# Orders of attention work by tables for even and odd steps, and expert loads in other steps

### Which function is being tuned?

```python
x = L0_attn_x                                  # (8, 512, 128) f32, normalised to xn
# attention: 16 heads of 8 columns, each mapped to a latent of 32
q_lat, k_lat, v_lat = q @ q2l_w.T + q2l_b, k @ kv2l_w.T + kv2l_b, v @ kv2l_w.T + kv2l_b
q_lat = q_lat * cos + _rotate_half(q_lat) * sin          # the same for k_lat
q_for_k = q_lat @ wqk_w.T + wqk_b
att = jnp.einsum('bhql,bhkl->bhqk', q_for_k, k_lat) * L ** (-0.5)
att = softmax(jnp.where(causal, att, -jnp.inf))
y_lat = jnp.einsum('bhqk,bhkl->bhql', att, v_lat)
y = (y_lat @ l2o_w.T + l2o_b).transpose(0, 2, 1, 3).reshape(B, T, C) @ cproj_w.T + cproj_b
# experts: shared swiglu, and one of 7 (top 1 of the sigmoid router) for each token
out = x + y + 0.5 / total_weight * shared_out + switched / total_weight
```

### What was edited?

Every engine's order within a step is now given by tables, one entry for even and one for odd steps. TENSOR_ORDER names the sixteen score products of a step, S by query for step n+2 and T by key for step n; the other tables name the place of each other piece of work, before the product of that number on TensorE and before the pass of that number on the other engines. Expert weights are loaded in steps 56 to 61, one expert a step but for step 60 with two, each with a semaphore of its own on which VectorE's split of that expert waits. Two loads of sorted rows go from steps 49 and 50 to steps 40 and 44.

```diff
@@ -49,6 +49,17 @@
 MASKED = -3.0e38
 SCALE = float(L) ** -0.5
 FIRST, LAST = -7, STEPS + 4
+W13_AT = {56: (0, 1), 57: (1, 2), 58: (2, 3), 59: (3, 4), 60: (4, 6), 61: (6, 7)}
+W13_PART = {e: k for k, es in enumerate(W13_AT.values()) for e in range(*es)}
+TENSOR_ORDER = ('SSTSTTTSSTSTSTST', 'SSSTTTSTSTTSSSTT')
+MAX_T_AT, PROJECT_AT, YT_AT, LATENT_AT, SUMS_AT, OUT_AT = ((4, 3), ((6, 16), (4, 16)), (8, 14), (12, 13),
+                                                           (1, 9), (6, 5))
+VALUES_AT = {(0, 5): ((2, True, False),),
+             (0, 8): ((3, False, False),),
+             (1, 2): ((0, False, False),),
+             (1, 5): ((1, False, True),)}
+MAX_LOW_AT, OUT_ADD_AT, ROPE_AT, SUMS_USED_AT = (2, 2), (3, 3), ((5, 8), (2, 8)), 5
+MAX_HIGH_AT, Y_COPY_AT, YT_COPY_AT, HIGH_K_AT, HIGH_Q_AT = (1, 0), (1, 6), 4, ((4, 6), (3, 3)), (6, 6)
...
-            WORK = {(0, -1): (add_q, 1, 1), (0, 1): (low_k, 1, 1), (1, 1): (add_k, 0, 0), (1, 2): (low_q, 1, 0),
-                    (2, -1): (low_q, 1, 1), (2, 0): (add_k, 0, 1), (3, -1): (add_q, 0, 0), (3, 2): (low_k, 0, 0)}
+            WORK = {(0, 0): (add_q, 1, 1),
+                    (0, 1): (low_k, 1, 1),
+                    (1, -1): (low_q, 1, 0),
+                    (1, 2): (add_k, 0, 0),
+                    (1, 3): (low_q, 1, 1),
+                    (2, 0): (add_k, 0, 1),
+                    (3, -1): (add_q, 0, 0),
+                    (3, 0): (low_k, 0, 0)}
...
-                act.dma_start(w13[:, es, :], d["w13"][:, es, :]).then_inc(w13_in, 16)
-
-            ROWS_AT, W13_AT, W2_AT = {49: 3, 50: 4, 51: 0, 53: 1, 55: 2}, {57: (0, 2), 58: (2, 4), 59: (4, 6), 60: (6, 7)}, 62
+                act.dma_start(w13[:, es, :], d["w13"][:, es, :]).then_inc(w13_in[W13_PART[es.start]], 16)
+
+            ROWS_AT, W2_AT = {40: 3, 44: 4, 51: 0, 53: 1, 55: 2}, 62
...
-                    if 0 <= n < STEPS:
+                for i in range(9):
+                    m = n + 1
+                    if i == MAX_HIGH_AT[n % 2] and 0 <= m < STEPS:
+                        act.wait_ge(mxT_ready, m + 1)
+                        if m >= 2:
+                            act.wait_ge(mx_in[m % 2], 32 * (m // 2))
...
+                    if (n % 2, i) == Y_COPY_AT and pair is not None:
...
+                    if i == YT_COPY_AT and pair is not None:
...
+                        if part == 3 and i == HIGH_K_AT[n % 2][f] and live(G):
+                            high_k(G, f)
...
+                    if wG is not None and i == HIGH_Q_AT[0]:
...
+                    if i < 8 and 0 <= n < STEPS:
...
-                    if i == 0 and 0 <= m < STEPS:
...
-                    if i == 7 and n % 2 == 1 and pair is not None:
...
+            def scores(m, i):
+
+                b = i % 2
+                q = QT - 1 - key_tile(b, i // 2)
+                w = max(P * (q + 1), 2 * P)
+                k = 8 * m + i
+                if i == 0:
+                    pe.wait_ge(filled[m % SLOTS], 48 * (m // SLOTS + 1))
+                if k >= SBANKS:
+                    pe.wait_ge(s_max, k - SBANKS + 1)
+                nc.tensor.matmul(S[k % SBANKS][:, 0:w], KQ[0:KROWS, 1, m % SLOTS, T * b + P * q:T * b + P * (q + 1)],
+                                 KQ[0:KROWS, 0, m % SLOTS, T * b:T * b + w], start=True, stop=True).then_inc(s_ready, 1)
+
+            def scores_by_key(n, i):
+
+                b = i % 2
+                j = key_tile(b, i // 2)
+                q0 = min(P * j, T - 2 * P)
+                k = 8 * n + i
+                if k == 0:
+                    pe.wait_ge(ones_set, 1)
+                if i == 0:
+                    pe.wait_ge(mx_in[n % 2], 32 * (n // 2 + 1))
+                if k >= 2:
+                    pe.wait_ge(exp_done, k - 1)
+                nc.tensor.matmul(ST[b][:, 0:T - q0], KQ[0:SROWS, 0, n % SLOTS, T * b + P * j:T * b + P * (j + 1)],
+                                 KQ[0:SROWS, 1, n % SLOTS, T * b + q0:T * (b + 1)], start=True, stop=True
+                                 ).then_inc(st_ready, 1)
...
-                for slot in range(QT):
-                    if 0 <= n + 2 < STEPS:
...
+                kinds = TENSOR_ORDER[n % 2]
+                for at in range(len(kinds) + 1):
                     m = n + 1
-                    if slot == 0 and 0 <= m < STEPS:
+                    if at == MAX_T_AT[n % 2] and 0 <= m < STEPS:
                         pe.wait_ge(s_max, 8 * m + 8)
                         m_free()
                         nc.tensor.transpose(MXT, mx[:, m % 2, :], ident).then_inc(mxT_ready, 1)
                         issued["mx"] += 1
...
-                    if slot in (1, 3) and live(G):
-                        project(G, part, (1, 3).index(slot))
+                    for ab in range(2):
+                        if at == PROJECT_AT[n % 2][ab] and live(G):
+                            project(G, part, ab)
                     pair, f = turn_part(n)
-                    if slot == 1 and pair is not None:
+                    if at == YT_AT[n % 2] and pair is not None:
...
-                    if slot == 2 and wG is not None:
+                    if at == LATENT_AT[n % 2] and wG is not None:
...
-                    if slot == 1 and pair is not None:
+                    if (n % 2, at) == SUMS_AT and pair is not None:
...
-                    if slot == 3 and pair is not None:
+                    if at == OUT_AT[n % 2] and pair is not None:
...
-                    if (n % 2, slot) == (0, 1) and pair is not None:
-                        value_round(pair, 2, True, False)
-                    if (n % 2, slot) == (0, 3) and pair is not None:
-                        value_round(pair, 3, False, False)
-                    if (n % 2, slot) == (1, 0) and pair is not None:
-                        value_round(pair, 1, False, False)
-                    if (n % 2, slot) == (1, 2) and pair is not None:
-                        value_round(pair, 0, False, True)
+                    if (n % 2, at) in VALUES_AT and pair is not None:
+                        for j, first, final in VALUES_AT[n % 2, at]:
+                            value_round(pair, j, first, final)
+                    if at < len(kinds):
+                        i = kinds[:at].count(kinds[at])
+                        if kinds[at] == "S" and 0 <= n + 2 < STEPS:
+                            scores(n + 2, i)
+                        if kinds[at] == "T" and 0 <= n < STEPS:
+                            scores_by_key(n, i)
...
-                    dve.wait_ge(w13_in, 16 * 4)
                     for m in range(STEPS - HG, STEPS):
                         dve.wait_ge(filled[m % SLOTS], 48 * (m // SLOTS + 1))
+                dve.wait_ge(w13_in[W13_PART[e]], 16)
...
-                for i in range(8):
+                for i in range(9):
...
+                    if i == MAX_LOW_AT[n % 2] and 0 <= m < STEPS:
...
+                    if i == OUT_ADD_AT[n % 2] and pair is not None:
...
+                        if i == ROPE_AT[n % 2][ab] and live(G):
...
+                    if i == SUMS_USED_AT and pair is not None:
...
+                    if i < 8 and 0 <= n + 2 < STEPS:
```

More of the change, by code:

```diff
@@ L953, in attention @@
     xres_in = sem("xres_in")
-    mixed_out, w13_in, w2_in = sem("mixed_out"), sem("w13_in"), sem("w2_in")
+    mixed_out, w2_in = sem("mixed_out"), sem("w2_in")
+    w13_in = [sem(f"w13_in{k}") for k in range(len(W13_AT))]
     xs_in = [sem(f"xs_in{i}") for i in range(XL)]
@@ L1173, in _ @@
                 wG, wf = latent_product(n)
-                for i in range(8):
-                    if 0 <= n < STEPS:
+                for i in range(9):
[4 more added lines that the diff above has]
+                            act.wait_ge(mx_in[m % 2], 32 * (m // 2))
+                        nc.scalar.copy(mxT[:, m % 2, 0, :], MXT).then_inc(mxT_high, 1)
+                    pair = values_of(n)
+                    if (n % 2, i) == Y_COPY_AT and pair is not None:
+                        act.wait_ge(pv_done, pair + 1)
+                        if pair:
+                            act.wait_ge(z_ready, pair)
+                        nc.scalar.copy(ysb[:], Y[:]).then_inc(y_copied, 1)
+                    pair, f = turn_part(n)
+                    if i == YT_COPY_AT and pair is not None:
+                        act.wait_ge(ynT_ready, 2 * pair + f + 1)
+                        if 2 * pair + f:
+                            act.wait_ge(out_ready, 2 * pair + f)
+                        nc.scalar.copy(yT[:].rearrange("c (t p) -> c t p", t=QT), M[:].rearrange("c (p t) -> c t p", t=QT)
+                                       ).then_inc(ynT_copied, 1)
+                    for f in range(2):
+                        if part == 3 and i == HIGH_K_AT[n % 2][f] and live(G):
+                            high_k(G, f)
+                    half = slice(T * wf, T * (wf + 1)) if wG is not None else None
+                    if wG is not None and i == HIGH_Q_AT[0]:
+                        act.wait_ge(wq_ready, 2 * (wG - 1) + wf + 1)
```

(48 more changed lines are left out.)

### What does the profiler show before the change?

How to read it: one execution, slowest core, us unless ns; L and a number is a source line. 1 busy time by engine, 2 the same in 40 slices (tenths; PEclk the granted TensorE clock), 3 DMA queues, 4 the chain that set the end, 5 groups by cost and what they waited for, 6 DMA issues and landing times.

```text
span 673.8 us, 13026 instructions
## 1 busy us (share of the span) xinstructions
PE 590.7 (88%) x3642; PEld 403.7 (60%) x3642; DVE 481.2 (71%) x1707; ACT 363.2 (54%) x905; POOL 367.2 (54%) x473
## 2 busy tenths in 40 slices
PE   5679989368999899999999999999999698899994
PEld 4557777235555555555555555555555354699993
DVE  4458765258888888878788777888876457577773
ACT  5764343015676676666676666766666355433320
POOL 4000768655666566655756756666663123077775
PEclk9789999757999999999999999999999878999997
DMA  9414964465767766757876676866878872033332
GB/s 310 155 63 151 276 196 173 114 156 127 174 155 181 166 147 159 173 128 173 202 162 146 156 161 154 200 151 157 201 180 186 198 177 85 32 28 34 33 33 27
DMA packets 52404, 99.02 MB, mean 147 GB/s; under 512 B 7120, under 2 KB 28496, under 8 KB 52208
## 3 DMA queue, kind: packets, MB, share of 16 engines
q1 hardware_dynamic: 33488, 68.34, 44.0%
q10 hardware_dynamic: 11472, 22.30, 10.5%
q0 software_dynamic: 7376, 7.55, 6.2%
HBM read 27.45 MB, written 19.87 MB: 70 GB/s over the span
## 4 chain that ended last, share of the span: by engine, by line
PE 39%; DVE 11%; issue 9%; DMA 7%; POOL 6%; ACT 6%; SPq 1%; ACTq 1%; DVEq 0%; POOLq 0%
PE bank L1351 10%; PE bank L1366 8%; PE bank L1252 8%; POOL out L1092 6%; DVE scratch L1503 6%; PE bank L1389 4%; PE bank L1268 3%; DMA KQ<-mxT 3%; PE bank L1398 2%; ACT prob L1183 2%; DVE tk L1461 2%; DMA out<-ye,token 2%; DMA KQ<-dkq 2%; DVE tq L1461 2%; ACT dkq L1209 1%
## 5 line engine op out<-in xcount | busy, mean ns | idle before, releaser
L1183 ACT ACTIVATE prob<-bank 128x512 f32<-128x512 f32 (+3 forms) x512 | 206.7, 435 | 137.9 <-PE bank L1366 133.8
L1503 DVE CUSTOM_DVE_ANT_0 scratch<-bank,late 128x512 bf16<-128x512 f32 (+3 forms) x512 | 229.4, 484 | 59.4 <-PE bank L1351 58.8
L1081 POOL TENSOR_SCALAR_AFFINE_SELECT prob<-prob 128x256 f32<-128x256 f32 x256 | 105.3, 412 | 173.1 <-ACT prob L1183 173.1
L1351 PE MATMUL bank<-KQ 96*128 96x256 f32 (+2 forms) x512 | 168.5, 402 | 17.2 <-DVE mx L1503 13.9
L1366 PE MATMUL bank<-KQ 98*128 98x256 f32 (+2 forms) x512 | 143.6, 351 | 14.5 <-ACT prob L1183 8.4
L1351 PEld LDWEIGHTS bank<-KQ 96*128 96x128 f32 x512 | 87.9, 197 | 110.5 <-DVE mx L1503 82.3
L1366 PEld LDWEIGHTS bank<-KQ 98*128 98x128 f32 x512 | 93.8, 195 | 41.6 <-ACT prob L1183 27.1
L1252 PE MATMUL bank<-prob,v_all 128*9 128x256 f32 (+3 forms) x1024 | 94.7, 444 | 0.2 <-ACT ysb L1196 0.2
L1092 POOL DMA_INDIRECT out<-ye,token x38 | 59.2, 1557 | 33.6 <-issue 15.6
L1268 PE MATMUL bank<-stk,wl 96*128 96x512 f32 x120 | 53.3, 444 | 15.4 <-PEq L273 7.8
L340 POOL DMA_INDIRECT sorted_x<-xn,pos x32 | 32.5, 1016 | 52.6 <-DVEq L794 43.8
(11 more groups left out here) (172 smaller groups left out, 957.6 us busy)
## 6 DMA issues: line engine op xcount, KB each, us to landing
KQ<-dkq SPq DMA_DIRECT2D x192, 256.0 KB, 3.9
stk<-latent ACTq DMA_DIRECT2D x42, 256.0 KB, 4.5
latent<-qkH SPq DMA_DIRECT2D x8, 512.0 KB, 2.8
latent<-qkL SPq DMA_DIRECT2D x8, 512.0 KB, 3.9
x<-in_x SPq DMA_DIRECT2D x12, 256.0 KB, 5.1
sorted_x<-pad_sb POOLq DMA_DIRECT2D x10, 260.0 KB, 5.5
w<-in_w ACTq DMA_DIRECT2D x3, 704.0 KB, 8.7
out<-x SPq DMA_DIRECT2D x8, 256.0 KB, 2.4
```

Of the source, the lines that this page charges most:

```text
L1081: nc.gpsimd.affine_select(out=diag, in_=diag, compare_op=ALU.is_ge, fill=0.0, base=0, pattern=[[0, 2], [1, P]], channel_multiplier=-1).the ...
L1183: nc.scalar.activation(prob[:, n % 4, cell, at:at + PW[j]], ST[i % 2][:, lo - q0:T - q0], ACT.Exp, scale=SCALE).then_inc(exp_done, 1)
L1351: nc.tensor.matmul(S[k % SBANKS][:, 0:w], KQ[0:KROWS, 1, m % SLOTS, T * b + P * q:T * b + P * (q + 1)], KQ[0:KROWS, 0, m % SLOTS, T * b:T ...
L1503: nc.vector.tensor_tensor_reduce(scratch[:, i % 2, 0:w], S[k % SBANKS][:, 0:w], mask[:, T - w:T], 1.0, MASKED, ALU.add, ALU.max, mx[:, m % ...
```

### How fast was the old version?

| | before |
|---|---|
| median of three runs | 678.47 us |
| profiled execution, its time | 675.56 us |
| its span in the profile | 673.8 us |
| TensorE matmuls busy | 590.7 us (88%) |
| VectorE busy | 481.2 us (71%) |
| ScalarE busy | 363.2 us (54%) |
| GpSimd busy | 367.2 us (54%) |
| chain that ended last | PE 39%, DVE 11%, issue 9%, DMA 7%, POOL 6%, ACT 6% |

### Faster or slower?

Run time went down by 2.8%.

The kernel with the change takes 657.39 us (median of ten runs, 655.65 to 659.85) beside 676.77 us before (median of ten, 673.14 to 679.32). The ratio is 0.972, with a 95% interval of 0.9694 to 0.9745: 2.8% faster. The predicted time was 658 us.

A forecast was written before the change was run, and what follows sets the result against it. TensorE and VectorE together were taken to hold the kernel between 300 and 500 us. Orders 10, transfers 8 and clock 3 made 21 us off 678.5, about 658 us, 8 times in 10 between 640 and 674.

The forecast's parts named there:

- The term for the orders: Over 64 steps, other products moved into TensorE's waits for a bank take 0.15 us a step off, 10 us.
- The term for the loads: One expert a step, starting one step earlier, takes away 8 of 12.2 us of row-maxima transfers in the chain.
- the first wait: Chain's transfer of row maxima, 8.61 us from 528 us, beginning as experts are loaded two a step beside it.
- The second wait: Chain's transfer of row maxima, 3.61 us from 565 us, part of the 12.2 us.
- The term for the clock: After the first stall the granted clock is 0.78 for 20 us; keeping it near full gives back perhaps 3 us.
- The warned-of block: In even steps three key-order products with two banks block TensorE on exponentials: 0.4 us a step, 26 us, ending at 693.

### Why was the prediction right, and which terms were not?

The kernel went from 676.77 to 657.39 us, and 658 was forecast. The mechanisms forecast were there, but that the number came out is in good part luck: 10 us for the orders, 8 for the transfers and 3 for the clock were forecast, and made alone the orders gave 16.5 us and the loads, with their clock, 4.9.

**The main cause** is the order of the work, above all the places between the score products at which the engines do their other work. With all new orders and the old load steps the kernel took 660.76 us beside 677.47 (ratio 0.9756, 0.9677 to 0.9835), and still 661.51 us (0.9765) with the score products in their old grouped sequence. Over twelve undisturbed steps TensorE's matmul records add up to 73.3 us before and 72.9 after, while the time fell from 79.0 to 73.0 us: the idle time of TensorE went from 5.67 to 0.14 us.

**The term for the orders was too small.** It was taken at 0.15 us a step, a little under half of the 0.36 us of direct idle time ahead of the two kinds of score product, 10 us in all. It measured 0.47 us a step where nothing stalls, and 16.5 us (0.26 us a step) net. The base was about right: 93.80 us busy of 100 from 400 to 500 us left 6.2 us idle ahead of all matmuls, 0.4 us a step. The share was wrong: not a little under half of the idle time went, but nearly all of it.

**Which orders work was left open** in the prediction. By single changes: the places of the value products alone took 677.7 us beside 676.42 (no change), the places of all other work alone 666.19 us beside 676.42 (ratio 0.9896, and 0.985 by the medians), both together 0.9765. In twelve steps these are 0.4, 2.3 and 4.1 us. The sequence of score products alone gave 0.9938 and 1.7 us in twelve steps, and on top of the places 1.5 us. So the sequence adds to the places, and the two kinds of places need each other. Why they do was not shown.

**The term for the loads was too large.** Eight of the 12.2 us in which the chain of waits stood on transfers were to go. With only the load steps changed the kernel took 671.81 us beside 677.47 (ratio 0.9928), 4.9 us. The mechanism was right: the two steps from 57 fell from 19.5 to 14.5 us, and the first wait from 8.61 to 4.72 us. A load that the forecast did not count runs beside the experts there, the residual of 512 KB from step 57, which took 12.3 us to land before; in the kernel after, cutting all such loads into quarters took these two steps from 16.7 to 14.3 us. The second wait, of 3.61 us, did not respond: it is the transfer of the last row maxima, and the wait was 3.71 us with the load steps changed alone and 3.43 us with the whole change. Its cause was not tried.

**The term for the clock, 3 us, was not found.** Behind the stall before, the granted clock stood at 0.50 to 0.60 (us, busy of TensorE's matmuls, then granted clock, DMA share, GB/s):

```profile
530.00:535.00 5.00, 1.29 (x6) 1.00 1.07 236
535.00:540.00 5.00, 3.22 (x15) 0.53 0.84 193
540.00:545.00 5.00, 5.00 (x25) 0.50 0.76 167
545.00:550.00 5.00, 5.00 (x30) 0.60 0.76 218
```

and in the kernel after it still falls behind the shorter stall:

```profile
515.00:520.00 5.00, 3.14 (x14) 0.97 1.06 264
520.00:525.00 5.00, 5.00 (x28) 0.50 0.75 179
525.00:530.00 5.00, 5.00 (x23) 0.51 0.68 164
```

By the shares shown, TensorE was at the low level, 1.2 GHz, for some 14 us before and 10 us after. What this shorter stretch is worth is part of the 4.9 us that the loads brought, not an addition to it. A second low stretch before, of 7 us from 566 us, is missing in the profile of the kernel after; instead two new ones of 7 us each stand behind the stalls from steps 9 and 43. Between 200 and 600 us the trace has 20.5 us at the low level before and 23.8 us after. A second profile of the same kernel after has 23.8 us too, 3.4 of them from 556 us.

**The warned-of block did arise, and cost little.** Three products by key in a row were to make TensorE stand behind the exponentials, at 0.4 us a step. They stand so in odd steps too, not in even ones alone. The weight loads of products by key do wait longer for exponentials (11.7 us of 100 instead of 6.0), but twelve steps have only 0.14 us of idle TensorE. Part of the block may hide in the records of the products: in the twelve steps one by key takes 369 ns instead of 335, 0.27 us for the eight of a step, and one by query 367 ns instead of 394, 0.22 us less. In the order itself a group of value products stands in one of the two places between the three, and a projection in the other; that these fill the wait is read from the order, not shown by a run.

**What was not foreseen is that the gain is given back to transfers.** The undisturbed steps alone call for some 30 us, the loads for 5, and 19 came. Shorter steps move the same bytes in less time: the DMA share over twelve steps went from 0.69 to 0.73, and where a load of 512 KB is added, the 4 KB of row maxima on which TensorE waits arrive late. The two steps from 9 take 17.5 us after the change and took 13.8 before. With that load cut into quarters over four steps, and nothing else changed, they take 11.9 us and the kernel 648.62 us beside 678.01, ratio 0.9586. The same kernel with the load in one piece took 659.11 us beside the same 678.01, so some 10 us stood at this load and at the same load in later steps. Not all of it was a gain of the orders given back: the kernel before stalls at the residual too, by 1 us or more at step 9 and beside the experts, and its load was never cut. The Trainium skill says in DMA: Bandwidth & Descriptors, section "Issuing engines are not separate DMA queues", that transfers begun by different engines run on the same 16 DMA engines and interleave. The traces agree: the row maxima come from the SyncE queue and the residual from the ScalarE queue, and a product waited until 6.8 us after the issue of the former. The two loads of sorted rows that the change moved forward seem to cost 2 us more: with them back in their old steps the kernel took 654.93 us, with an interval that overlaps that of 659.11. Where the rest went stays open.

### What carries over to other kernels?

When several engines pass banks to each other in program order, try moving the places of each engine's long side work together: here one part of the tables gave nothing alone, the other half of what both gave, and all of it took nearly all the idle time. Price a reordering by all the idle time of the binding engine in an undisturbed stretch, not by half of it without a reason, and compare kernels by the length of such a stretch of the same work, not by the busy row, which can fill up without the time falling. And when steps get shorter, look next at the bursts of transfers in them: one large load beside a small one that is waited for is cheap to cut into parts over several steps.

### What did the runs show of the hardware?

A load of 512 KB in one issue (from step 9, in the kernel after) took 8.4 us to land beside the step's other transfers. Its quarters, in four steps, took 4.0 to 6.3 us each, and TensorE was idle for 0.25 us of the 24 us around them (208 to 232 us). Behind a stall in which TensorE was busy for 1.40 of 4 us the granted clock was 0.50 in the next 4 us, although TensorE was recorded busy for all of them. The low level lasted while the engine was recorded busy again: some 10 us behind the stall near step 57 in the kernel after, and some 14 us in the kernel before.
